# Attention scores from two 12-bit float32 parts (34 rows a head, head pairs in the two row halves of TensorE) in place of three bf16 parts (96 rows)

## The edit

q and k are split into two float32 parts, the upper one by clearing the low 12 bits of the word, the lower one the exact remainder. A head has four products of 8 rows, and two shift rows: 34 rows in place of 96. Even heads of a group stand in partitions 0 to 33, odd ones in 64 to 97, and the score matmul reads them as float32r. The mean of k is now taken off by VectorE before the square and the split; both splits are made by VectorE alone. HBM copies of the parts are float32.

```diff
-NSPLIT = 3
+NSPLIT = 2
 PROD = NSPLIT * NSPLIT * DH
-STACK = 96
+ROWS = PROD + NSPLIT
+HALF_P = 64
+HIGH = -(1 << 12)
...
-        kparts_d = dram("kparts_d", [B * H, 5 * DH, S], BF16)
-        qparts_d = dram("qparts_d", [B * H, NSPLIT * DH, S], BF16)
-        shift_d = dram("shift_d", [B * H, NSPLIT, S], BF16)
+        kparts_d = dram("kparts_d", [B * H, 3 * DH, S], F32)
+        qparts_d = dram("qparts_d", [B * H, NSPLIT * DH, S], F32)
+        shift_d = dram("shift_d", [B * H, NSPLIT, S], F32)
...
-        kst = [sb(f"kst{u}", [STACK, HPG, S], BF16, attention) for u in range(2)]
-        qst = [sb(f"qst{u}", [STACK, HPG, S], BF16, attention) for u in range(2)]
+        kst = [sb(f"kst{u}", [P, HPG // 2, S], F32, attention) for u in range(2)]
+        qst = [sb(f"qst{u}", [P, HPG // 2, S], F32, attention) for u in range(2)]
...
             def load_products(it, u, done):
-                for rep in range(NSPLIT):
-                    rows = slice(rep * NSPLIT * DH, (rep + 1) * NSPLIT * DH)
-                    sp.dma_start(kst[u][rows, :, :], kg[rep * DH:(rep + NSPLIT) * DH]).then_inc(done, 16)
-                    sp.dma_start(qst[u][rows, :, :], qg).then_inc(done, 16)
+                for odd in range(2):
+                    kg, qg = of_heads(kparts_d, it * 2 + u, odd), of_heads(qparts_d, it * 2 + u, odd)
+                    for rep in range(NSPLIT):
+                        first = HALF_P * odd + rep * NSPLIT * DH
+                        rows = slice(first, first + NSPLIT * DH)
+                        sp.dma_start(kst[u][rows, :, :], kg[rep * DH:(rep + NSPLIT) * DH]).then_inc(done, 16)
+                        sp.dma_start(qst[u][rows, :, :], qg).then_inc(done, 16)
...
                 for k in units_of(gl):
-                    c, hd = k // HPG, k % HPG
-                    mm = pe.matmul(PS[:, 3 * (g % 2) + k % GU, :], kst[u][:, hd, c * P:(c + 1) * P],
-                                   qst[u][:, hd, ih * QH:(ih + 1) * QH], start=True, stop=True)
+                    c, pair, odd = k // HPG, k % HPG // 2, k % 2
+                    rows = slice(HALF_P * odd, HALF_P * odd + ROWS)
+                    mm = pe.matmul(PS[:, 3 * (g % 2) + k % GU, :], kst[u][rows, pair, c * P:(c + 1) * P].bitcast(F32R),
+                                   qst[u][rows, pair, ih * QH:(ih + 1) * QH].bitcast(F32R), start=True, stop=True)
...
-            act.wait_ge(s["k_mean"], 1)
-            act.activation(parts[1][:, 0, :], k_f[0][:, :], ACT.Identity, bias=kneg[:, 0:1]).then_inc(s["k_parts_ready"], 1)
-            act.activation(k_sq[:, 0, :], k_f[0][:, :], ACT.Square, bias=kneg[:, 0:1]).then_inc(s["k_sq_ready"], 1)
-            act.wait_ge(s["q_rest"], 1)
-            act.activation(parts[0][:, 1, :], q_f[0][:, :], ACT.Copy).then_inc(s["q_parts_ready"], 1)
-            act.wait_ge(s["k_rest"], 1)
-            act.activation(parts[1][:, 1, :], k_f[0][:, :], ACT.Copy).then_inc(s["k_parts_ready"], 1)
-            act.wait_ge(s["k_mean"], 2)
-            act.activation(k_sq[:, 1, :], k_f[1][:, :], ACT.Square, bias=kneg[:, 1:2]).then_inc(s["k_sq_ready"], 1)
+            for b in range(B):
+                act.wait_ge(s["k_centred"], b + 1)
+                act.activation(k_sq[:, b, :], k_f[b][:, :], ACT.Square).then_inc(s["k_sq_ready"], 1)
...
+            def split(f, which):
+                ready = s["k_parts_ready" if which else "q_parts_ready"]
+                done = n_parts[which]
+                dve.tensor_scalar(high[which][:, :].bitcast(I32), f[:, :].bitcast(I32), HIGH, None, ALU.bitwise_and
+                                  ).then_inc(ready, 1)
+                dve.wait_ge(ready, done + 1)
+                dve.tensor_tensor(f[:, :], f[:, :], high[which][:, :], ALU.subtract).then_inc(ready, 1)
+                n_parts[which] += 2
...
-            dve.scalar_tensor_tensor(k_f[0][:, :], k_f[0][:, :], kneg[:, 0:1], parts[1][:, 0, :], ALU.add, ALU.subtract
-                                     ).then_inc(s["k_rest"], 1)
+            split(k_f[0], 1)
```

More of the change, by code:

```diff
@@ L13 @@
 F32 = mybir.dt.float32
+F32R = mybir.dt.float32r
 BF16 = mybir.dt.bfloat16
@@ L114, in build @@
         top1, warm = sb("top1", [1, 1]), sb("warm", [1, 1])
-        mx, shp = sb("mx", [P, BT]), sb("shp", [BT, NSPLIT, P], BF16)
+        mx, shp = sb("mx", [P, BT]), sb("shp", [BT, NSPLIT, P])
         shr = sb("shr", [BT, P])
@@ L123, in build @@
             k_f = [sb(f"k_f{b}", [P, S], F32, region) for b in range(B)]
-            parts = [sb("q_parts", [P, NSPLIT, S], BF16, region), sb("k_parts", [P, NSPLIT, S], BF16, region)]
-            bound = sb("bound", [B * QUAD, S], BF16, region)
+            high = [sb("q_high", [P, S], F32, region), sb("k_high", [P, S], F32, region)]
+            bound = sb("bound", [B * QUAD, S], F32, region)
             split_end = nc.sbuf_base
@@ L130, in build @@
         statT = sb("statT", [NST, T])
+        if nc.sbuf_base < split_end:
+            sb("pad", [P, (split_end - nc.sbuf_base + 3) // 4])
         assert nc.sbuf_base >= split_end
@@ L192, in build @@
                  "q_ps lat_ps k_ps v_ps lat_ready k_f_ready k_mean v_ready q_f_ready "
-                 "q_rest k_rest q_parts_ready k_parts_ready q_stored k_stored "
+                 "q_f0_ready k_centred q_parts_ready k_parts_ready q_stored k_stored "
                  "q_sq_ready k_sq_ready heads_ready lengths_ps bound_step bound_ready gate_ready gate_ps flag_ready bound_stored "
@@ L228, in _ @@
             sp.wait_ge(s["zero_set"], 1)
-            sp.dma_start(shift_d[:, 1:NSPLIT, :], zero[0:2 * B * H, :, :].rearrange("p n d -> p (n d)").bitcast(BF16)
+            sp.dma_start(shift_d[:, 1:NSPLIT, :], zero[0:2 * B * H, :, :].rearrange("p n d -> p (n d)")
                          ).then_inc(s["zero_stored"], 16)
@@ L234, in store_parts @@
                 for part_no in range(NSPLIT):
+                    part = [(high[t] if part_no == 0 else (q_f, k_f)[t][b])[:, :] for t in range(2)]
                     sp.wait_ge(s["q_parts_ready"], NSPLIT * b + part_no + 1)
-                    sp.dma_start(qparts_d[b * H:(b + 1) * H, part_no * DH:(part_no + 1) * DH, :],
-                                 parts[0][:, part_no, :]).then_inc(s["q_stored"], 16)
+                    sp.dma_start(qparts_d[b * H:(b + 1) * H, part_no * DH:(part_no + 1) * DH, :], part[0]
+                                 ).then_inc(s["q_stored"], 16)
@@ L238, in store_parts @@
                     sp.wait_ge(s["k_parts_ready"], NSPLIT * b + part_no + 1)
-                    for slot in range(part_no, 5, NSPLIT):
-                        sp.dma_start(kparts_d[b * H:(b + 1) * H, slot * DH:(slot + 1) * DH, :],
-                                     parts[1][:, part_no, :]).then_inc(s["k_stored"], 16)
-            def load_products(it, u, done):
-                first = (it * 2 + u) * HPG
-                kg = kparts_d[bass.ds(first, HPG)].rearrange("h r t -> r h t")
-                qg = qparts_d[bass.ds(first, HPG)].rearrange("h r t -> r h t")
-                for rep in range(NSPLIT):
-                    rows = slice(rep * NSPLIT * DH, (rep + 1) * NSPLIT * DH)
-                    sp.dma_start(kst[u][rows, :, :], kg[rep * DH:(rep + NSPLIT) * DH]).then_inc(done, 16)
-                    sp.dma_start(qst[u][rows, :, :], qg).then_inc(done, 16)
+                    for slot in range(part_no, 3, NSPLIT):
+                        sp.dma_start(kparts_d[b * H:(b + 1) * H, slot * DH:(slot + 1) * DH, :], part[1]
+                                     ).then_inc(s["k_stored"], 16)
@@ new lines, in of_heads @@
+            def of_heads(rows_d, group, odd):
+                by_group = rows_d.rearrange("(g m a) r t -> g a r m t", m=HPG // 2, a=2)
+                return by_group[bass.ds(group, 1), odd].rearrange("g r m t -> (g r) m t")
+            def load_products(it, u, done):
+                for odd in range(2):
[5 more added lines that the diff above has]
+                        sp.dma_start(qst[u][rows, :, :], qg).then_inc(done, 16)
@@ L253, in load_shift @@
             def load_shift(it, u):
-                sg = shift_d[bass.ds((it * 2 + u) * HPG, HPG)].rearrange("h r t -> r h t")
-                sp.dma_start(qst[u][PROD:PROD + NSPLIT, :, :], sg).then_inc(stacks_in[u], 16)
+                for odd in range(2):
+                    first = HALF_P * odd + PROD
+                    sp.dma_start(qst[u][first:first + NSPLIT, :, :], of_heads(shift_d, it * 2 + u, odd)
+                                 ).then_inc(stacks_in[u], 16)
             def row_maxima():
@@ L270, in _ @@
             sp.wait_ge(s["stack_set"], 4)
-            sp.wait_ge(s["q_stored"], 16 * 3)
-            sp.wait_ge(s["k_stored"], 16 * 5)
+            sp.wait_ge(s["q_stored"], 16 * 2)
+            sp.wait_ge(s["k_stored"], 16 * 3)
             load_products(0, 0, stacks_in[0])
@@ L280, in _ @@
                 store_parts(1)
-                sp.wait_ge(s["q_stored"], 16 * 3 * B)
-                sp.wait_ge(s["k_stored"], 16 * 5 * B)
```

(61 more changed lines are left out.)

## The program it belongs to

```python
# x: (B=2, S=1024, D=128), H=16 heads of DH=8, latent of 32
q = (x @ Wq + bq).reshape(B, S, H, Dh)
latent = x @ Wl + bl
k = (latent @ Wk + bk).reshape(B, S, H, Dh)
v = (latent @ Wv + bv).reshape(B, S, H, Dh)
scores = jnp.einsum('bihd,bjhd->bhij', q, k) * SCALE
attn = jax.nn.softmax(scores, axis=-1)
out = jnp.einsum('bhij,bjhd->bihd', attn, v).reshape(B, S, D) @ Wo + bo
x = layernorm(x + out)
x = layernorm(x + routed_experts(x))   # 32 experts, top 2 of a router, capacity 80; 16 adapters
```

## The kernel as it stood

| | before |
|---|---|
| median of 3 runs | 484.27 us (484.06 to 485.7) |
| time of the profiled execution | not listed apart from these three runs |
| span of the profiled execution | 483.2 us |
| mean granted clock of TensorE | 0.913 |
| TensorE matmul busy | 411.9 us (85%) |
| ScalarE busy | 307.5 us (64%) |
| VectorE busy | 217.7 us (45%) |
| GpSimd busy | 106.7 us (22%) |
| first score matmul | 41.27 us |
| DMA | 40.72 MB, 27005 packets |

### Profiler output for the unedited kernel

The page is one execution under the profiler, slowest core; times in us unless marked ns, Lnnn a source line. Parts: engine busy times, 40 slices in busy tenths (PEclk is TensorE's granted clock), DMA queues, the critical chain, the costliest instruction groups (busy, mean ns, idle before and its releaser), DMA issues.

```text
span 483.2 us, 6914 instructions
## 1 busy us (share of the span) xinstructions
PE 411.9 (85%) x2463; PEld 165.3 (34%) x2468; DVE 217.7 (45%) x440; ACT 307.5 (64%) x320; POOL 106.7 (22%) x101
## 2 busy tenths in 40 slices
PE   8985999999999999999999999999057799979500
PEld 2621222222222212222242232364023489969500
DVE  4482044214412441244157888759989222212163
ACT  2744899999999999999978989834000013312226
POOL 9200030000000000000001110101600577777602
PEclk9857999999999999999999999977659989989955
DMA  4269699424000440005311000000000048720062
GB/s 131 65 177 215 198 332 425 143 54 77 0 0 13 87 100 0 0 0 100 66 35 43 2 0 24 1 20 1 1 0 1 21 117 276 267 82 17 15 178 87
DMA packets 27005, 40.72 MB, mean 84 GB/s; under 512 B 3784, under 2 KB 16528, under 8 KB 26984
## 3 DMA queue, kind: packets, MB, share of 16 engines
q1 hardware_dynamic: 24872, 38.66, 27.9%
q0 software_dynamic: 2048, 1.72, 1.5%
q10 hardware_dynamic: 64, 0.07, 0.1%
HBM read 31.45 MB, written 9.90 MB: 86 GB/s over the span
## 4 chain that ended last, share of the span: by engine, by line
PE 63%; issue 11%; DVE 8%; ACT 7%; DMA 6%; POOL 3%; ACTq 0%; SPq 0%; POOLq 0%; DVEq 0%
PE PS L425 23%; PE PS L446 23%; ACT probs L703 4%; PE PS L606 4%; PE PS L628 2%; DMA xrow<-x_d,gidx 2%; PE PS L478 2%; POOL xrow L1263 1%; DVE xres L1158 1%; POOL routed_d L1269 1%; PE PS L611 1%; PE PS L363 1%; PE PS L629 1%; DMA shift_d<-bound 1%; DMA xT_s<-in_xT 1%
## 5 line engine op out<-in xcount | busy, mean ns | idle before, releaser
L703 ACT ACTIVATE probs<-PS 128x1536 f32<-128x1536 f32 (+1 forms) x176 | 240.5, 1412 | 29.6 <-PE PS L425 27.9
L425 PE MATMUL PS<-qst,kst 96*128 96x512 bf16 x512 | 138.7, 388 | 7.8 <-DMA qst<-shift_d 5.1
L446 PE MATMUL PS<-probs,vst 128*32 128x512 f32 x1024 | 136.7, 606 | 0.1
L425 PEld LDWEIGHTS PS<-qst,kst 96*128 96x128 bf16 x512 | 37.4, 98 | 149.2 <-ACT probs L703 101.8
L904 DVE LOAD_MASK_SELECT den<-PS x16 | 0.2, 14 | 145.1 <-PE PS L446 145.1
L761 ACT ACTIVATE sil<-PS 128x320 f32<-128x320 f32 (+1 forms) x32 | 11.8, 371 | 72.0 <-PE PS L606 69.2
L906 DVE RECIPROCAL den<-den 128x512 f32<-128x512 f32 x16 | 53.6, 3353 | 0.6
L1210 POOL COPY vst<-v_s 128x256 f32<-128x256 f32 x8 | 3.2, 401 | 184.9 <-PE PS L446 143.5
L1263 POOL DMA_INDIRECT xrow<-x_d,gidx x32 | 31.1, 971 | 38.5 <-issue 38.2
L446 PEld LDWEIGHTS PS<-probs,vst 128*32 128x32 f32 x1024 | 20.2, 108 | 55.3 <-issue 53.8
L352 PE MATMUL PS<-zero 128*128 128x512 bf16 x116 | 36.3, 476 | 2.3 <-DVE zero L787 1.5
(11 more groups left out here) (207 smaller groups left out, 378.7 us busy)
## 6 DMA issues: line engine op xcount, KB each, us to landing
ring<-in_wgroups SPq DMA_DIRECT2D x16, 960.0 KB, 7.0
kst<-kparts_d SPq DMA_DIRECT2D x24, 192.0 KB
qst<-qparts_d SPq DMA_DIRECT2D x24, 192.0 KB
kparts_d<-k_parts SPq DMA_DIRECT2D x10, 256.0 KB, 4.6
routed_d<-zero SPq DMA_DIRECT2D x8, 256.0 KB, 3.3
rt<-routed_d SPq DMA_DIRECT2D x8, 256.0 KB, 4.7
qparts_d<-q_parts SPq DMA_DIRECT2D x6, 256.0 KB, 5.5
xT_s<-in_xT SPq DMA_DIRECT2D x2, 512.0 KB, 5.2
```

Source lines behind the costliest of these rows:

```text
L425: mm = pe.matmul(PS[:, 3 * (g % 2) + k % GU, :], kst[u][:, hd, c * P:(c + 1) * P], qst[u][:, hd, ih * QH:(ih + 1) * QH], start=True, stop= ...
L446: mm = pe.matmul(PS[32 * hd:32 * hd + 32, 6 + u, :], vst[u][:, c, hd, :], probs[:, of % ERING, k % GU, :], start=(c == 0), stop=(c == BT - 1),
L703: act.activation(probs[:, g % ERING, 0:n, :], PS[:, 3 * (g % 2):3 * (g % 2) + n, :], ACT.Exp, scale=SCALE).then_inc(s["exp_done"], 1)
```

## Timing with the edit

The kernel now needs 24.6% more time.

The changed kernel takes 603.37 us (median of four runs, 601.25 to 608.97) beside 484.83 us for the kernel before (also four runs, 484.06 to 485.7): a ratio of 1.246 (95% interval 1.241 to 1.251). The forecast was 472.5 us, between 467 and 482, so the time ended on the other side and far outside the range.

What follows compares the result with a forecast made beforehand. TensorE was taken to bound attention, with ScalarE's Exp close behind and the limit after the change. Attention's gain of 14 us less 2, with zero before it and router and experts untouched, gave 484.3 - 12 = 472; predicted 472.5 us, between 467 and 482.

Steps and rivals of the forecast that it cites:

- TensorE sets the end in attention, ScalarE is close behind, and with shorter scores Exp becomes the limit: Attention: TensorE needs 15.9 us a half pass, Exp on ScalarE 15.03; with TensorE at 13.4, Exp would be the limit.
- A float32r matmul streams as fast as the bf16 one and the two row halves run at the same time: Attention scores: 512 columns stream equally fast in both forms and halves overlap, so three scores need two slots.
- Three scores take about 0.5 us: Score matmuls in attention: a group of three takes about 0.5 us in place of 0.76 us.
- Attention wins 12 us: Attention: wins what ScalarE idles, 14 us over 16 half passes, less 2 us for remaining handovers and the end stretch.
- The stage before attention is even, give or take 1.5 us: Before attention: bytes about the same, one VectorE and ScalarE step leaves the chain, another joins; zero, give or take 1.5 us.
- The change leaves the weighing alone, and a half pass of TensorE takes 11 x 0.5 + 7.9 = 13.4 us: Attention: 11 score groups at 0.5 us plus unchanged weighing of 7.9 us give TensorE 13.4 us a half pass.
- A fall of the granted clock once TensorE idles between groups would point the same way: Attention: TensorE idling between groups could lower its clock and make the kernel slower; no separate size, slower overall 0.14.
- The strongest rival priced ahead: Attention scores: float32 weight load not hidden, halves don't overlap; 18.9 us a half pass, kernel near 532 us; slower overall 0.14.

## Review

### Why the prediction was wrong

The main cause of the 119 us is TensorE's granted clock. The changed score matmuls span 34 rows of the array each where they spanned 96, and in a loop with such scores the clock stayed at 0.50 for over 300 us, though TensorE was busy 80.00 of 80 us (0.50 is 1.2 GHz, 1.00 is 2.4 GHz). Widening them to the 64 rows of their half, with zeros in the added rows, brings the clock back to 1.00 and the kernel from 603.4 to 484.5 us (ratio 1.000 to before, 0.996 to 1.003). Cutting the bf16 scores of the kernel before to 34 rows, with nothing else changed, loses it in the same way: 651.8 us, clock 0.50.

Point by point:

- *TensorE sets the end in attention, ScalarE is close behind, and with shorter scores Exp becomes the limit.* Right, once the clock is restored: with 64 rows, 30 of them zeros, ScalarE is busy 97.32 of 100 us. At 0.50 TensorE stayed the limit and ScalarE was busy 49.35 of 80 us.
- *A float32r matmul streams as fast as the bf16 one and the two row halves run at the same time.* The second part is right: with all 128 rows, one matmul at a time, three scores took 0.89 us, and 0.66 us in the two halves, where both matmuls of a pair start within 4 ns. The Trainium skill (TensorEngine Tiling (Array Packing), Key Properties) says that different tiles can load weights and multiply in parallel; these two numbers agree. The first part is nearly right: the 0.89 us of float32r stand beside 0.76 us in bf16. In the traces the second of three float32r matmuls starts 0.34 us behind the first and the third 0.24 us behind the second; in bf16 it is 0.23 and 0.22.
- *Three scores take about 0.5 us.* Too low: 0.66 us at clock 1.00. The third score starts 0.33 us behind the pair, not 0.25. A half pass of TensorE is then about 15 us (32 scores at 0.22 and 8 key blocks at 0.99), level with the 15.03 us that Exp takes, not the 13.4 us of the sum. The float32r weight load is recorded at 184 ns, the bf16 one at 98; that this makes the difference between 0.5 and 0.66 is argued, not shown.
- *Attention wins 12 us.* With the clock restored it won 9.3 us (267.0 to 257.7). As the change stands, it lost 112.6 us.
- *The stage before attention is even, give or take 1.5 us.* Missed: attention starts 4.8 us later (5.5 with the zero rows). For 3.3 us of it, the shift rows land in 7.5 in place of 4.2 us, behind 16-row stack loads that move 122 GB/s. With the clock restored, this and a tail that is 4.1 us longer ate the whole win in attention, 9.3 us.
- *The change leaves the weighing alone, and a half pass of TensorE takes 11 x 0.5 + 7.9 = 13.4 us.* This is the step that failed. Each term of that sum came from a row at granted clock 1.00, and nothing in the forecast asked whether the changed loop would be granted it. It ran at 0.50: the half pass took 25.6 us where it had taken 15.9. Of these 9.7 us, 7.0 are in the weighing, whose code is untouched (8 key blocks at 1.86 in place of 0.99 us), and 2.7 in the scores.
- *"A fall of the granted clock once TensorE idles between groups would point the same way."* The direction was seen, but it had no time of its own, and the condition was wrong: in the steady loop TensorE was busy all the time. What had shrunk was the part of the array that each score matmul spans. The strongest rival priced ahead (weights not hidden, halves one after the other, 532 us) didn't happen.

How the 112.6 us add up: the changed attention ran at clock 0.50 for 318 us (46 to 364 us), which is 12.4 half passes of 25.6 us. Each lost 9.7 us, 120 us together; the 3.6 half passes behind the rise won about 8 us back. The clock came back only when the output projection put 128-row float32 matmuls between the scores: during the first eight records here, during the third set of eight with the bf16 scores cut to 34 rows.

A page bears on this. The Trainium skill (TensorE: Matmul & The Clock Gate, What's actually happening) says that the throttled state is the default and that activity releases it, by how busy the array has recently been. By that rule, if busy means occupied by matmuls, this loop would be at full clock; the trace differs, with 80.00 of 80 us busy at 0.50, and the measurement decides: here the rows of the score matmuls counted as well.

Filling the waits ahead of attention and between its first groups with matmuls on zeros doesn't make the change safe: four executions of that took 478.6 to 566.9 us, as the clock held for longer or shorter.

Three things stay open. Where the limit lies is not known: no run had between 34 and 64 rows in pairs, or between 34 and 96 one at a time. What follows attention took 1.2 us longer in the changed kernel and 4.1 us with the zero rows; there the experts' matmuls ran at a granted clock of 0.61 for 10 us, and why is open. That the stack loads cause the later start was read from the traces, and no run changed them.

### What to carry to other kernels

Before you shrink the rows of a TensorE-bound loop, look at its granted clock and treat it as something that the change can lose: a full busy share didn't guard it, and neither did the weighing matmuls of the same loop, which span 128 rows (32 columns each) and fill over half of its time (25 x 1.86 of 80 us). Padding a short contraction with zero rows cost no matmul time here (0.66 us a group with 34 rows and with 64) and was worth 119 us, though it brought the kernel only back to where it had been. When a term's time comes from a row at clock 1.00, put the same term at 0.50 beside it as a priced rival whenever the change lowers the work per matmul, and look for an unchanged group (here the weighing, 606 to 957 ns) as the first sign of it afterwards.

### What the runs showed of the hardware

- The granted clock followed the rows that the score matmuls span, not only whether TensorE is busy: 34-row scores kept it at 0.50 for over 300 us in bf16 one at a time and in float32r pairs; 64-row pairs and single 128-row matmuls raised it about 9 and 5 us after the first scores. The weighing matmuls, 128 rows by 32 columns, were the same in all of them.
- What stood in the added rows didn't matter: they gave the same with -1 against 0 (482.8 us) and with 0 against 0 (484.5 us), and 128-row matmuls on nothing but zeros held the clock at 1.00 (4.00 of 4 us busy, 38 to 42 us).
- Holding the high level is easier than reaching it: the 34-row loop kept 1.00 for over 60 us in one run and from 366 us to the end of attention in the changed kernel. It lost it behind waits in which TensorE was busy 1.30 of 2 us, and no trace shows it regained before the 128-row projections. The loop with 64 rows went through the same kind of waits at 1.00: TensorE busy 3.09 of 4 us from 112 to 116 us, where the 34-row loop had 3.10 of 4 us before its fall.
- Row halves overlap in float32r too (0.89 us for three scores one at a time, 0.66 us in halves), but that is not two thirds of the 0.76 us of three bf16 matmuls in sequence.
